# Eight steps of a feed-forward layer placed between the heads of the attention layer ahead of it

**Profile.** How to read it: one execution, slowest core, us unless ns; L and a number is a source line. 1 busy time by engine, 2 the same in 40 slices (tenths; PEclk the granted TensorE clock), 3 DMA queues, 4 the chain that set the end, 5 groups by cost and what they waited for, 6 DMA issues and landing times.

```text
span 1331.0 us, 35488 instructions
## 1 busy us (share of the span) xinstructions
PE 1259.3 (95%) x11100; PEld 836.7 (63%) x11100; DVE 906.8 (68%) x1924; ACT 848.2 (64%) x1849; POOL 676.3 (51%) x1169
## 2 busy tenths in 40 slices
PE   6999999999999998768899999999999989999998
PEld 3667676767766765544565656666666546666665
DVE  6878878887888873659999988888888842111110
ACT  2566777767777775556888888888888853222111
POOL 4577788787878765055455445555555211000000
PEclk9999999999999998988999999999999999999999
DMA  8554555445544430033444444444454400000000
GB/s 208 121 135 106 117 119 117 103 117 116 116 113 112 102 85 6 13 80 89 93 105 94 96 95 103 112 103 101 103 113 99 85 2 16 16 16 16 16 16 32
DMA packets 90486, 113.34 MB, mean 85 GB/s; under 512 B 13971, under 2 KB 80275, under 8 KB 82739
## 3 DMA queue, kind: packets, MB, share of 16 engines
q1 hardware_dynamic: 89216, 111.25, 36.3%
q10 hardware_dynamic: 1206, 1.29, 0.3%
HBM read 18.66 MB, written 4.19 MB: 17 GB/s over the span
## 4 chain that ended last, share of the span: by engine, by line
PE 72%; DVE 9%; POOL 6%; issue 4%; ACT 3%; DMA 3%; SPq 1%; POOLq 0%; ACTq 0%; DVEq 0%
PE bank L477 13%; PE bank L437 12%; PE bank L453 11%; PE bank L699 8%; PE bank L690 8%; PE bank L435 5%; DVE row_max L1131 5%; POOL probs L1355 4%; PE bank L489 4%; PE bank L541 2%; PE bank L508 2%; DMA Ks<-Ks 1%; PE bank L648 1%; PE bank L518 1%; PE bank L529 1%
## 5 line engine op out<-in xcount | busy, mean ns | idle before, releaser
L1131 DVE TENSOR_REDUCE row_max<-bank 128x2 f32<-128x384 f32 (+1 forms) x1024 | 597.7, 616 | 110.5 <-PE bank L437 106.2
L735 ACT ACTIVATE probs<-bank 128x384 f32<-128x384 f32 (+1 forms) x1024 | 536.8, 542 | 162.2 <-PE bank L453 151.5
L437 PE MATMUL bank<-Ks,Qs 96*128 96x192 bf16 (+1 forms) x2048 | 372.1, 263 | 15.1 <-DVE row_max L1131 8.8
L453 PE MATMUL bank<-Qs,Ks 128*128 128x192 bf16 (+1 forms) x2048 | 365.6, 260 | 13.5 <-ACT probs L735 12.4
L1355 POOL TENSOR_SCALAR_AFFINE_SELECT probs<-probs 128x256 f32<-128x256 f32 (+1 forms) x512 | 259.3, 530 | 98.7 <-ACT probs L735 78.3
L437 PEld LDWEIGHTS bank<-Ks,Qs 96*128 96x128 bf16 x2048 | 186.7, 99 | 125.8 <-DVE row_max L1131 39.4
L477 PE MATMUL bank<-probs,V 128*32 128x192 f32 (+1 forms) x4096 | 248.3, 360 | 7.2 <-POOL probs L1355 5.9
L453 PEld LDWEIGHTS bank<-Qs,Ks 128*128 128x128 bf16 x2048 | 185.7, 97 | 45.4 <-ACT probs L735 31.7
L435 PE MATMUL bank<-band,ident 128*128 128x384 bf16 x512 | 168.6, 329 | 1.4 <-DMA Ks<-Ks 1.0
L477 PEld LDWEIGHTS bank<-probs,V 128*32 128x32 f32 x4096 | 107.3, 109 | 87.2 <-issue 43.8
L1292 DVE TENSOR_TENSOR X<-bank,X 128x256 f32 (+1 forms) x32 | 13.6, 424 | 185.6 <-PE bank L699 185.6
(11 more groups left out here) (114 smaller groups left out, 1614.3 us busy)
## 6 DMA issues: line engine op xcount, KB each, us to landing
Ks<-Ks SPq DMA_DIRECT2D x64, 576.0 KB
Qs<-Qs SPq DMA_DIRECT2D x128, 192.0 KB
Qs<-Qp SPq DMA_DIRECT2D x192, 64.0 KB
Ks<-Kp SPq DMA_DIRECT2D x192, 64.0 KB
X<-in_x SPq DMA_DIRECT2D x4, 1024.0 KB, 13.4
side<-in_ctx_crossed SPq DMA_DIRECT2D x32, 128.0 KB, 2.1
side<-in_ctx SPq DMA_DIRECT2D x32, 128.0 KB, 2.1
out<-X SPq DMA_DIRECT2D x8, 512.0 KB, 3.0
```

The costliest lines, as they stand in the source:

```text
L437: last = nc.tensor.matmul(dst[:, blk * win:(blk + 1) * win], Qs[0:SHIFT_ROW, pair[1], h, blk * P:(blk + 1) * P], Ks[0:SHIFT_ROW, pair[1], ...
L453: last = nc.tensor.matmul(dst[:, blk * win:(blk + 1) * win], Ks[:, pair[1], h, blk * P:(blk + 1) * P], Qs[:, pair[1], h, start(blk):start( ...
L735: nc.scalar.activation(probs[:, h % 8, 0:2 * win], exp_bank[h % 2][:, 0:2 * win], ACT.Exp, scale=SCALE).then_inc(s["exped"], 1)
L1131: nc.vector.tensor_reduce(row_max[:, pair[1], h // HEADS, 0, h % HEADS * 2:h % HEADS * 2 + 2], bank_of(pair, h)[:, 0:2 * win].rearrange("p ...
```

**Old kernel.**

| what | value |
|---|---|
| median of three executions | 1335.5 us |
| the profiled execution: its own time | 1332.8 us |
| the profiled execution: its span in the trace | 1331.0 us |
| TensorE busy | 1259.3 us (95%) |
| VectorE busy | 906.8 us (68%) |
| ScalarE busy | 848.2 us (64%) |
| GpSimd busy | 676.3 us (51%) |
| mean granted TensorE clock | 0.984 |

**Task.**

```python
x = x + attention0(layernorm(x), ctx)        # 8 heads, |i - j| <= 64
# feed-forward layer 0, on h = layernorm(x):
out = (h @ weight) * scale                   # (..., 256) x (256, 256)
norm = max(|out|, eps)
out = out * tanh(norm) / (norm + eps)
out = out * min(0.99 / max(|out|, eps), 1)
x = x + out
x = x + attention1(layernorm(x), ctx)
x = x + feed_forward1(layernorm(x))
```

**Change tried.** Steps 0 to 7 of feed-forward layer 0 are issued inside the last iteration of attention layer 0, one after each head with an odd number (`FILL = 8`). The loop of steps begins at n = 8, and the tail of layer 0 moves from n = 0..8 to n = 8..16; everything else in `between` keeps its n. The step's buffers are no longer slices of `probs` but have space of their own, for which `q_rest`, `k_rest` and `normed` shrink from three copies to one, with stricter waits. The step's PSUM banks are chosen anew: up to n = 8 all transposes use bank 0, and the products of n < 8 use banks 1 and 5. The scaling of the weight by GpSimd moves from the iteration of pair 31 to that of pair 28.

```diff
+FILL = 8
...
-        q_rest = sb("q_rest", [P, RING, T])
-        k_rest = sb("k_rest", [P, RING, T])
+        q_rest = sb("q_rest", [P, T])
+        k_rest = sb("k_rest", [P, T])
...
-        normed = sb("normed", [P, RING, 2, 2, CH])
+        normed = sb("normed", [P, 2, 2, CH])
...
-        ff0_xT = [probs[:, n // 2, n % 2 * T:(n % 2 + 1) * T] for n in range(FF0_RING)]
-        ff0_xn = [probs[:, 2 + n // 2, n % 2 * T:(n % 2 + 1) * T] for n in range(FF0_RING)]
-        junk = probs[:, 4, :].rearrange("p (a t) -> p a t", a=2)
+        ff0_xT = sb("ff0_xT", [P, FF0_RING, T])
+        ff0_xn = sb("ff0_xn", [P, FF0_RING, T])
+        junk = sb("junk", [P, 2, T])
...
+        def ff0_filling(step):
+            def beside(n, h):
+                if n == PAIRS - 1 and h % 2 == 1 and h // 2 < FILL:
+                    step((h // 2 // FF0_RING, h // 2 % FF0_RING))
+            return beside
+
         def ff0_steps(step, between):
-            for n in range(PAIRS + max(FF0_LAG)):
+            for n in range(FILL, PAIRS + max(FF0_LAG)):
                 between(n)
                 step((n // FF0_RING, n % FF0_RING))
...
+        def ff0_turn_bank(n):
+            return bank[2 if n > FILL and n % 2 else 0], n if n <= FILL else n - 1
+
+        def ff0_bank(n):
+            if n < FILL:
+                return bank[(1, 5)[n % 2]], n - 1
+            return bank[(1, 5, 3, 4)[n % 4]], n - 1 if n < FILL + 2 else n - FF0_RING + 1
...
             def ff0(pair):                                   # TensorE
+                if n == 0:
+                    e.wait_ge(L[0]["maxed"], PAIRS * HPP)
+                if n == FILL:
+                    e.wait_ge(L[0]["exped"], PAIRS * HPP)
                 if active(pair, FF0_RING):
+                    dst, copied = ff0_turn_bank(n)
                     e.wait_ge(f_xn, n + 1)
-                    wait_some(e, f_xTs, n - 1)
+                    wait_some(e, f_xTs, copied)
...
-            e.wait_ge(L[0]["maxed"], PAIRS * HPP)
-            e.wait_ge(L[0]["exped"], PAIRS * HPP)
-            e.wait_ge(ff0_scaled, 2)
+            _, run, tail = tensor_attention(e, 0, tensor_prepare, ff0_filling(ff0))
+            run(-AHEAD)
             iteration, run, next_tail = tensor_attention(e, 1)
             def between(n):
-                if n in tail:
-                    tail[n]()
+                if n - FILL in tail:
+                    tail[n - FILL]()
...                                                          # each engine's iteration, after head h
+                    if beside and isinstance(r[0], int):
+                        beside(num(r), h)
...                                                          # VectorE
-                wait_some(e, s[f"{name}_parts"], num(pair) - RING + 1)
-                nc.vector.scalar_tensor_tensor(out=rest[:, pair[1], :], in0=job_bank[bk][:, 0:T],
+                wait_some(e, s[f"{name}_parts"], num(pair))
+                nc.vector.scalar_tensor_tensor(out=rest[:, :], in0=job_bank[bk][:, 0:T],
...
-            e.wait_ge(ffn_ready, PREP_BLOCKS)
-            e.wait_ge(L[0]["pv_done"], PAIRS * 4 - 1)
             ff0_steps(ff0, between)
...
         def pool_prepare(e, n):
-            if n == PAIRS - 1:
+            if n == PAIRS - 4:
                 e.wait_ge(ff0_in, FF0_LOADS * 16)
```

More of the change, by code:

```diff
@@ L416, in _, with tensor_attention @@
             e.wait_ge(stored, PAIRS // CHUNK * 16)
-        def tensor_attention(e, l, extra=None):
+        def tensor_attention(e, l, extra=None, beside=None):
             s = L[l]
@@ L552, in turn_back @@
                     last = nc.tensor.transpose(job_bank["B"][:, blk * P:(blk + 1) * P],
-                                               normed[:, pair[1], blk, :, :].rearrange("p a c -> p (a c)"), ident[:, :])
+                                               normed[:, blk, :, :].rearrange("p a c -> p (a c)"), ident[:, :])
                 last.then_inc(s["B_filled"], 1)
@@ L628, in _ @@
             e.wait_ge(weights0_in, 2 * 16)
-            _, run, tail = tensor_attention(e, 0, tensor_prepare)
-            run(-AHEAD)
             def ff0(pair):
                 n, u = num(pair, FF0_RING), pair[1]
+                if n == 0:
+                    e.wait_ge(L[0]["maxed"], PAIRS * HPP)
+                if n == FILL:
+                    e.wait_ge(L[0]["exped"], PAIRS * HPP)
                 if active(pair, FF0_RING):
+                    dst, copied = ff0_turn_bank(n)
                     e.wait_ge(f_xn, n + 1)
-                    wait_some(e, f_xTs, n - 1)
+                    wait_some(e, f_xTs, copied)
                     for blk in range(2):
-                        last = nc.tensor.transpose(bank[u % 2][:, blk * P:(blk + 1) * P],
-                                                   ff0_xn[u][:, blk * P:(blk + 1) * P], ident[:, :])
+                        last = nc.tensor.transpose(dst[:, blk * P:(blk + 1) * P],
+                                                   ff0_xn[:, u, blk * P:(blk + 1) * P], ident[:, :])
                     last.then_inc(f_xT, 1)
@@ L644, in ff0 @@
                 if active(late, FF0_RING):
+                    dst, kept = ff0_bank(n)
+                    if n == 0:
+                        e.wait_ge(ff0_scaled, 2)
+                    if dst is pv_bank:
+                        e.wait_ge(L[0]["heads_out"], PAIRS)
                     e.wait_ge(f_xTs, n + 1)
-                    wait_some(e, f_keep, n - 1 if ff0_early(late) else n - FF0_RING + 1)
+                    wait_some(e, f_keep, kept)
                     for blk in range(2):
-                        last = nc.tensor.matmul(ff0_bank(late)[:, 0:T], ff0_xT[u][:, blk * P:(blk + 1) * P],
+                        last = nc.tensor.matmul(dst[:, 0:T], ff0_xT[:, u, blk * P:(blk + 1) * P],
                                                 ff0_w[:, blk, :], start=(blk == 0), stop=(blk == 1))
                     last.then_inc(f_mm, 1)
-            e.wait_ge(L[0]["maxed"], PAIRS * HPP)
-            e.wait_ge(L[0]["exped"], PAIRS * HPP)
-            e.wait_ge(ff0_scaled, 2)
+            _, run, tail = tensor_attention(e, 0, tensor_prepare, ff0_filling(ff0))
+            run(-AHEAD)
             iteration, run, next_tail = tensor_attention(e, 1)
             def between(n):
-                if n in tail:
-                    tail[n]()
+                if n - FILL in tail:
+                    tail[n - FILL]()
                 if n == 22:
@@ L720, in _, with scalar_attention @@
             down_chunk(PAIRS // CHUNK - 1, 1)
-        def scalar_attention(e, l, extra=None):
+        def scalar_attention(e, l, extra=None, beside=None):
             s = L[l]
@@ L751, in high_part @@
                     rest = q_rest if name == "q" else k_rest
-                    nc.scalar.activation(parts[:, u, 0, :], rest[:, u, :],
+                    nc.scalar.activation(parts[:, u, 0, :], rest[:, :],
                                          ACT.Copy).then_inc(s[f"{name}_high"], 1)
@@ L908, in _ @@
             e.wait_ge(weights0_in, 2 * 16)
-            _, run, tail = scalar_attention(e, 0, scalar_prepare)
-            run(-AHEAD)
             def ff0(pair):
@@ L916, in ff0 @@
                     wait_some(e, f_mm, n - FF0_RING + 1)
-                    nc.scalar.activation(ff0_xT[u], bank[u % 2][:, 0:T], ACT.Copy).then_inc(f_xTs, 1)
+                    nc.scalar.activation(ff0_xT[:, u, :], ff0_turn_bank(n)[0][:, 0:T], ACT.Copy).then_inc(f_xTs, 1)
                 late = at(pair, -FF0_LAG[1], FF0_RING)
@@ L922, in ff0 @@
                     wait_some(e, f_sq, n - 1)
-                    nc.scalar.activation(junk[:, u % 2, :], ff0_bank(late)[:, 0:T], ACT.Square,
+                    nc.scalar.activation(junk[:, u % 2, :], ff0_bank(n)[0][:, 0:T], ACT.Square,
                                          accum_out=sumsq[:, bass.ds(n, 1)]).then_inc(f_sq, 1)
+            _, run, tail = scalar_attention(e, 0, scalar_prepare, ff0_filling(ff0))
+            run(-AHEAD)
             def root(chunk, first, end):
@@ L1107, in vector_apply, with vector_attention @@
                                     rstd[:, bass.ds(pair_value, 1)], ALU.subtract, ALU.mult).then_inc(signal, 1)
-        def vector_attention(e, l, extra=None, within=None):
+        def vector_attention(e, l, extra=None, within=None, beside=None):
             s = L[l]
@@ L1171, in normalise @@
                 e.wait_ge(s["rcp_done"], num(pair) + 1)
-                wait_job(e, s, l, "B", "back", at(pair, -RING), "filled")
+                wait_job(e, s, l, "B", "back", at(pair, -1), "filled")
                 nc.vector.tensor_tensor(
-                    normed[:, pair[1], :, :, :].rearrange("p a b (j i d) -> p (a b j) i d", i=2, d=HD),
+                    normed[:, :, :, :].rearrange("p a b (j i d) -> p (a b j) i d", i=2, d=HD),
                     turned[:, :, :, 0:HD], rcp[:, :, :].unsqueeze(3).broadcast_to([P, HPP, 2, HD]),
@@ L1235, in _ @@
             e.wait_ge(weights0_in, 2 * 16)
```

(22 more changed lines are left out.)

**Effect.** The edit hardly moved the run time (-0.24%).

The change took 1332.5 us (median of 13 executions, 1331.12 to 1334.6), the kernel before 1335.5 us (13 beside it, 1334.47 to 1338.42). The ratio is 0.9976, with a 95% interval of 0.9969 to 0.9983: 3 us less, 2.3 to 4.1 by the interval.

The account below looks back on a forecast made before the run. TensorE and ScalarE were taken to share the limit in the last pair's heads, with engines waiting for one another in the steps behind. Terms -17.2 + 6 + 5 = -6 us gave 1329.5 us, range 1324.5 to 1335.

Parts of the forecast that it names:

- 17.2 us away ahead of step 8: Between attention layer 0 and feed-forward layer 0: removing steps 0 to 7 ahead of step 8 saves 17.2 us.
- the last pair's heads grow by 6 us: Last pair of attention layer 0: eight transposes and six products, 7.3 us, put the value products about 6 us later.
- a shorter mask wait: Last mask of attention layer 0: TensorE's 2.78 us wait shrinks, with products beside it and the scaling off GpSimd; not priced.
- the tail among steps 8 to 16 cost 5 us: Steps 8 to 16: cross mix waits of 3.17 and 2.31 us, some 3 us vector work, partly hidden; taken as 5 us.
- kept all of the gain to the end: From step 22, where attention layer 1 starts: all of the 6 us gain is kept.
- some 4 us go if the clock falls again behind step 8: Behind step 8: if the clock falls again, some 4 us of the gain are lost.
- the gain of nearly 10 us that it forecast for a full clock: Between attention layer 0 and feed-forward layer 0: if the clock stays full, the gain nears 10 us.
- strongest way to slower: Steady loops: single buffer copies make VectorE or GpSimd wait 0.2 us in 60 iterations, 12 us, giving 1341; held unlikely.

**Why the prediction was right in direction and range, and twice too large.**

The main cause of the measured 3.0 us (1335.5 to 1332.5 us, ratio 0.9976, interval 0.9969 to 0.9983) is the scaling of the weight, which no longer stands in GpSimd's way to the last mask, and not the moving of the eight steps. With that scaling moved alone, one line of the diff, the kernel took 0.9986 of the time before (0.9977 to 0.9995), 1.9 us less; timed beside it, the full change took 0.9982 (0.9973 to 0.9991), 2.4 us less. With all of the change but the moved steps it took 0.9978 (0.9965 to 0.9991), 2.9 us less. Against that, the change with its moved steps was 0.3 us quicker in one timing and 0.5 us slower in the other, with some 2 us of uncertainty: nothing that can be told from zero. So the direction and the range came out right in good part by a line of the diff that the prediction had not priced, and not by the saving that it added up.

The traces say the same. They are measured from the last scores of attention layer 0 to the first scores of attention layer 1, and there the moved steps were worth 0.9 and 1.3 us in two profiles of the change against one without them. Moving the steps took a stretch of 15.8 us away, and gave back 6.8 us in the last pair's heads and 8.0 us in steps 8 to 16, which leaves about 1 us at the end of them.

Point by point:

- The prediction took 17.2 us away ahead of step 8. In the profile of before, steps 0 to 7 lay between 522.25 and 539.46 us, and that stretch is gone. But it was mostly the tail of the last pair, a chain through all engines that has to run in any case; the eight steps lay in its waits.
- It let the last pair's heads grow by 6 us, from 7.3 us of added work at 0.27 us a transpose and 0.86 us a product. The last value products come 5.3 us later behind the last scores, so the size was near. It hides two terms: the moved steps cost 6.8 us (14.7 us behind the last scores without them, 21.4 with them), and the scaling off GpSimd's way gives 1.4 back. The prediction had named the scaling only as part of a shorter mask wait. The 0.86 us stands in none of its rows, where four product instructions take 1.03 us, but the trace of before has it as the distance from such a group to what follows (557.97 to 558.84 us).
- It let the tail among steps 8 to 16 cost 5 us, with part of it hidden. This is the step that failed. The stretch from the last value products to the update of X in step 16 took 22.0 us, where the one from the tail's last update to it had taken 14.0: 8.0 us more, and 6.6 in a second profile of the change. VectorE goes through its instructions in the order of the program, and the updates of X with pairs 30 and 31 stood in it in steps 14 and 16, ahead of the next pair's normalisation. They waited 3.68 and 2.98 us for the cross mix, and TensorE then stood idle 2.21 us each time. With these two updates and the last cross mix moved two to four steps later, and the eight steps kept where the change put them, the waits went and the kernel took 0.9942 of the time before (0.9924 to 0.9960): 4.5 us less than with the change alone, or 5.3 by the change's other timing, both from other sets of executions.
- It kept all of the gain to the end, as attention layer 1 starts from step 22. It was not all kept. The lead was 3.9 us at the update in step 16 (47.4 to 43.4 us behind the last scores) and 2.3 us at the first scores of layer 1 (84.9 to 82.6). Of the lost 1.6 us, 1.3 went right behind step 16: up to the end of TensorE's idle stretch of 1.67 us it took 9.6 us (550.90 to 560.53), in the kernel before 8.3 (553.45 to 561.76), and the granted clock was 0.82 in it, against 1.00 in the kernel before.
- It let some 4 us go if the clock falls again behind step 8. The clock fell: 0.84, 0.84 and 0.81 in the three windows from 530 to 560 us, each time behind an idle stretch of 2.2 to 2.3 us, and a group of products took 1.8 to 1.9 us where it takes 1.03. With extra products in these gaps the clock stayed at 1.00, VectorE's two waits for the cross mix shrank to 1.99 and 1.66 us, and the seam was 2.8 us shorter in the trace. Yet the timed executions showed no gain on the change (0.9975, 0.9963 to 0.9986, where the change had 0.9976). So neither the 4 us nor the gain of nearly 10 us that it forecast for a full clock are there; that the low clock costs 1 or 2 us is not excluded, and why the trace's 2.8 us do not show in the time stays open. The Trainium skill, in "TensorE: Matmul & The Clock Gate", "Part 1: The HAM clock gate", has a gate pass half or all of the clock's pulses depending on how busy TensorE has been, at 1.2 or 2.4 GHz. By these two levels, and as an estimate, the products behind a gap take at most twice as long, and the trace agrees with 1.81 us against 1.03 for one group.
- Its strongest way to slower was that the single copies of the rest buffers cost 12 us in the loops. They don't: 21 iterations of layer 0 took 314.9 us in both kernels, where 0.2 us in each would be 4.2 us.

The range of 1324.5 to 1335 us held the time. The sum with the measured terms is -17.2 + 5.3 + 8.0 = -3.9 us at the update in step 16; 6 us were forecast for the end, 3.0 were measured.

Two things more stay open. With four steps moved in place of eight there was no gain (1.0001, 0.9985 to 1.0017), though its one profile shows a seam as short as that of the change. And with the two updates out of the way, the eight moved steps were worth 2.0 us in the traces, 3.7 with a chance fall of the clock taken off, and about 5 us by the times (0.9942 against 0.9978, from two sets of executions).

**What to carry to other kernels.**

When work is moved out of a stretch, ask what that stretch was made of: here it was a latency chain with the steps lying in its waits, so 17 us of span held little that moving the steps could save. A piece of a tail that waits for another engine should not stand in an engine's program ahead of work that a third engine needs; here such pieces waited 3.68 and 2.98 us, and not at all two to four steps later. And split a large diff by its lines before crediting its main idea: by the medians, one line that took 1.4 us off the way to the last mask had 1.9 of the 2.4 us that the whole change had beside it.

**What was not expected of the hardware.**

The clock fell behind gaps of 2.2 to 2.3 us: TensorE was busy 7.68 of the 10 us from 530 to 540 us in the profile of the change, the gap was 2.32 us, and the group of products right behind it took 1.81 us in place of 1.03. Three groups of extra products of about 1.9 us each, in the same gaps, kept the granted clock at 1.00 from 520 to 560 us.

The same gap did not always do the same. Every one of the ten profiles, of eight kernels, has an idle stretch of TensorE of 3.08 or 3.09 us between 560 and 571 us, with the same instructions behind it. In five of them the clock stayed up and the three transposes and products behind the stretch took 3.3 us; in the other five it fell and they took 5.0 us. Both happened in the two profiles of the change. One profile of a stretch therefore carries 1.7 us of chance from this place alone. The sum over a seam varied as well: in two profiles of the kernel before it took 84.9 and 84.0 us, in two of the change 82.6 and 82.2.

The timed executions of one kernel spread over 3.5 us in the change's first timing and over 8.9 us with four steps moved.
